# The last attention group: when its routing, its expert weight transposes and its output heads are issued

### Which function is being tuned?

```python
# layer 1: 8 (here 32) batches of 64 tokens, 16 heads of 64
xn, ln_lat = layer_norm(ctx, g1, b1), layer_norm(x, g2, b2)
q = ln_lat @ Wq;  k, v = split(concat([xn, ln_lat]) @ Wkv)
weight = where(mask, q @ k^T * scale, -max)
x = x + tanh(g_xattn) * (softmax(weight) @ v) @ Wout
# layer 2: 8 experts (D 128, F 512), top 2, capacity 320 rows for each expert and choice
logits = layer_norm(x) @ gate_w.T
top2, idx = top_k(softmax(logits), 2);  top2 = top2 / sum(top2)
pos = cumsum(onehot(idx)) - 1           # a row's place among those of its expert
disp[e, pos] = x rows;  out_e = (silu(disp @ wi_gate^T) * (disp @ wi_up^T)) @ wo^T
x = x + tanh(g_ffn) * sum over the 2 choices of top2 * out_e[pos]
```

### What does the change do?

Four things: (1) The output heads of a group are spread over all 8 halves, two in each, and in the last group over its first 4 halves, four in each. (2) In the last group, group 6's residual and routing move into halves 4 to 7, in a bank of their own (`q_bank[1]`); the first 8 heads of group 7 are all issued in half 7 and the other 8 in one piece behind the last mix. (3) Weight turns 0, 1 and 2 go into halves 1, 2 and 6 of the last group, turns 3 and 4 stand ahead of the last mix, and the splits of turns 22 and 23 follow the splits of expert 0's rows; the banks of the turns change. (4) The last mix uses `sc_bank[0]` in place of `pxb`. Beside these, the logits are read from the bank without a copy, and the layer norm statistics of g+2 are taken in two halves of the group.

```diff
@@ -44,8 +44,8 @@
-HEADS_OF_SLOT = {1: (0, 2), 2: (2, 4), 3: (4, 6), 4: (6, 8), 5: (8, 11), 6: (11, 14), 7: (14, 16)}
-HEADS_OF_SLOT_LAST = {1: (0, 4), 2: (4, 8), 3: (8, 11), 4: (11, 14), 5: (14, 16)}
+HEADS_OF_SLOT = {i: (2 * i, 2 * i + 2) for i in range(HALVES)}
+HEADS_OF_SLOT_LAST = {i: (4 * i, 4 * i + 4) for i in range(4)}
...
@@ -279,7 +278,12 @@
-        W_BANK = (sc_bank[0], q_bank[0], sc_bank[1], q_bank[1])
+        W_SLOTS = (1, 2, 6)
+        W_BANK = ((q_bank[0],) * 4 + (sc_bank[1], tr_bank, px_bank, sc_bank[0])
+                  + 3 * (q_bank[0], sc_bank[1], sc_bank[0], q_bank[1]) + (q_bank[0], sc_bank[1], px_bank, y_bank))
+        W_PARKED = 2
+        assert len(W_BANK) == len(W_TURNS)
...
@@ -303,6 +307,18 @@
             return xe_t[:, p, part, 0:512] if j == 0 else xe_t[:, p, part, 512:ROWS]
+
+        def mix_bank(v):
+
+            return LAST_MIX_BANK if isinstance(v, int) and v == LAST - 1 else px_bank
+
+        def chain_bank(n):
+
+            return q_bank[1] if isinstance(n, int) and n == NG - 2 else r_bank
+
+        def bank_used_by(t):
...
@@ -573,13 +589,13 @@
                     if ln and i == 5:
                         ln_shift(g + 2, p)
+                    if not more and i == 5:
+                        token_rstd(g - 1)
+                        number_tokens(g - 1, 1 - p)
                     if tail and i == 5:
                         count_tokens(g - 2)
                     if tail and i == 6:
                         scatter(g - 2, p, 0)
-                    if not more and i == 6:
-                        token_rstd(g - 1)
-                        number_tokens(g - 1, 1 - p)
                     if tail and i == 7:
...
@@ -718,11 +734,16 @@
+
+            def weights_round(t):
+                act.wait_ge(w_turned, t + 1)
+                e, j = W_TURNS[t]
+                act.copy(flat(ewt[e][:, j, 0]), W_BANK[t][:]).then_inc(w_hi, 1)
...
@@ -730,6 +751,8 @@
                         copy_xnt(g - 2)
+                    if not more and i == 7:
...
@@ -745,8 +768,10 @@
-                    if y and i == (7 if more else 5):
+                    if y and i == (7 if more else 3):
                         copy_y(g - 1)
+                    if not more and i in W_SLOTS:
+                        weights_round(W_SLOTS.index(i))
...
@@ -755,30 +780,26 @@
             px_round(LAST - 2, 1, HALVES - 2)
-            probs_round(LAST - 1, 1, False)
-            weights_round(0)
-            copy_xnt(NG - 2)
+            gate_ratio(NG - 2)
+            weights_round(3)
             px_round(LAST - 1, 1, HALVES - 1)
-            weights_round(1)
-            gate_ratio(NG - 2)
+            weights_round(4)
+            weights_round(5)
             copy_y(NG - 1)
-            for t in range(2, 7):
-                weights_round(t)
+            weights_round(6)
+            weights_round(7)
             copy_xnt(NG - 1)
-            weights_round(7)
             weights_round(8)
             gate_ratio(NG - 1)
             act.activation(silu_warm[:], tanhs[:, 0:1], ACT.Silu)
-            for t in range(9, 3 * E):
+            for t in range(9, 3 * E - W_PARKED):
                 weights_round(t)
             turn_round(0, 0, 0)
             turn_round(0, 0, 1)
+            for t in range(3 * E - W_PARKED, 3 * E):
+                weights_round(t)
 
             def hid_round(e, u):
...
@@ -936,9 +957,9 @@
                     pe.wait_ge(X_lo, g + 1)
-                if not early:
+                if mix_bank(v) is px_bank and not early:
                     pe.wait_ge(px_lo, v)
-                product(px_bank[:], lambda a: X[:, p, a, i % GB], lambda b: probs_t[:, i % 2, b], 512
...
@@ -999,6 +1030,8 @@
+                    if not more and i == 7:
+                        transpose_xn(g - 1, 1 - p)
...
@@ -1027,24 +1060,17 @@
-                    if not more and i == 6:
-
-                        pe.wait_ge(slot_done, g - 1)
+                    if not more and i == 4:
+
+                        pe.wait_ge(q_copied, NG * 8)
                         transpose_y(g - 1)
+                    if not more and i in W_SLOTS:
+                        turn_weights(W_SLOTS.index(i))
                     if not more and i == 7:
-                        out_heads(g, p, 0, HEADS // 4)
+                        route_logits(g - 1)
+                        out_heads(g, p, 0, HEADS // 2)
...
@@ -1062,34 +1088,31 @@
             mix(LAST - 2, NG - 1, 1, HALVES - 2, False)
             transpose_probs(LAST - 1, 1, False)
-            transpose_xn(NG - 2, 0)
-            turn_weights(0)
-            out_heads(NG - 1, 1, HEADS // 4, HEADS // 2)
-            mix(LAST - 1, NG - 1, 1, HALVES - 1, False)
-            turn_weights(1)
-            turn_weights(2)
-            route_logits(NG - 2)
-            out_heads(NG - 1, 1, HEADS // 2, 3 * HEADS // 4)
-            positions(NG - 2)
-            out_heads(NG - 1, 1, 3 * HEADS // 4, HEADS)
             turn_weights(3)
             turn_weights(4)
+            positions(NG - 2)
+            mix(LAST - 1, NG - 1, 1, HALVES - 1, False)
+            turn_weights(5)
+            out_heads(NG - 1, 1, HEADS // 2, HEADS)
+            turn_weights(6)
+            turn_weights(7)
+            transpose_y(NG - 1)
+            turn_weights(8)
+            transpose_xn(NG - 1, 1)
+            turn_weights(9)
+            route_logits(NG - 1)
             pe.wait_ge(slot_done, NG - 1)
-            transpose_y(NG - 1)
-            for t in range(5, 8):
-                turn_weights(t)
-            transpose_xn(NG - 1, 1)
-            route_logits(NG - 1)
-            turn_weights(8)
-            turn_weights(9)
+            turn_weights(10)
+            turn_weights(11)
             positions(NG - 1)
-            for t in range(10, 3 * E):
+            for t in range(12, 3 * E):
                 turn_weights(t)
             pe.wait_ge(slot_done, NG)
             turn(0, 0, 0, 1)
             turn(0, 0, 1, 1)
+            pe.wait_ge(w_lo, 3 * E - W_PARKED - 2)
             for _ in range(10):
-                pe.transpose(px_bank[:, 0:P], ident[:], ident[:])
+                pe.transpose(q_bank[1][:, 0:P], ident[:], ident[:])
...
@@ -1103,6 +1126,8 @@
+                if f == 0 and isinstance(e, int) and e == 0:
+                    pe.wait_ge(w_lo, 3 * E - W_PARKED + k + 1)
...
@@ -1127,7 +1152,7 @@
-                        pe.wait_ge(w_lo, 3 * E)
+                        pe.wait_ge(w_lo, 3 * E - W_PARKED)
...
@@ -1150,10 +1175,13 @@
         def _(dve):
+            def ln_stats_of(n, p, loads, batches):
+                dve.wait_ge(in_tok[p], loads * 48)
+                for b in batches:
+                    dve.bn_stats(stats[:, b], tok[:, p, b]).then_inc(stats_step, 1)
+
             def ln_stats(n, p, loads):
-                dve.wait_ge(in_tok[p], loads * 48)
-                for b in range(GB):
-                    dve.bn_stats(stats[:, b], tok[:, p, b]).then_inc(stats_step, 1)
+                ln_stats_of(n, p, loads, range(GB // 2, GB))
                 dve.wait_ge(stats_step, n * 2 * GB + GB)
...
@@ -1261,11 +1294,10 @@
                 dve.wait_ge(logits_done, n + 1)
-                step(dve.tensor_copy(flat(logits[:]), r_bank[:, 0:TC * E]))
                 apart(dve)
-                step(*(dve.max(top[:, c], logits[:, c]) for c in range(TC)))
+                step(*(dve.max(top[:, c], logits(n, c)) for c in range(TC)))
                 dve.tensor_tensor(gap[:], top[:, :, 1], top[:, :, 0], ALU.subtract).then_inc(gap_done, 1)
-                step(*(dve.max_index(top_i[:, c], top[:, c], logits[:, c]) for c in range(TC)))
...
@@ -1328,13 +1364,19 @@
                         residual(g - 2, p, h - 1)
+                    if not more and i == 4:
+                        residual(g - 1, 1 - p, NG // 2 - 1)
                     if not more and i == 6:
-                        residual(g - 1, 1 - p, NG // 2 - 1)
+                        token_norm(g - 1, 1 - p)
+                    if not more and i in W_SLOTS:
+                        weights_rest(W_SLOTS.index(i))
                     if not more and i == 7:
-                        token_norm(g - 1, 1 - p)
+                        route(g - 1)
+                    if ln and i == 1:
+                        ln_stats_of(g + 2, p, h + 2, range(GB // 2))
                     if ln and i == 2:
                         ln_stats(g + 2, p, h + 2)
-                    if more and i == 3:
+                    if more and i == 4:
...
@@ -1353,29 +1395,26 @@
-            def weights_rest(t):
-                e, j = W_TURNS[t]
-                rest(flat(ewt[e][:, j, 1]), W_BANK[t % 4][:], flat(ewt[e][:, j, 0]), w_hi, t + 1, w_lo)
-
+            probs_rest(LAST - 1, 1)
             px_rest(LAST - 2, 1, HALVES - 2)
-            probs_rest(LAST - 1, 1)
-            weights_rest(0)
+            weights_rest(3)
             px_rest(LAST - 1, 1, HALVES - 1)
-            route(NG - 2)
             place(NG - 2, 0)
-            weights_rest(1)
```

(79 more changed lines are left out.)

6 lines of the change are left out of this document (3 added, 3 removed).

### What did one profiled run look like?

One profiled execution on the slowest core, in us unless ns is written; L12 is line 12 of the kernel. 1 busy time (PEld: TensorE's weight loads), 2 busy tenths in 40 slices (PEclk: granted clock), 3 DMA queues, 4 the chain that ended last, 5 costly groups with the idle time before them and its releaser, 6 DMA issues.

```text
span 419.1 us, 8916 instructions
## 1 busy us (share of the span) xinstructions
PE 378.0 (90%) x2822; PEld 346.7 (83%) x2822; DVE 289.0 (69%) x803; ACT 298.1 (71%) x962; POOL 229.0 (55%) x297
## 2 busy tenths in 40 slices
PE   7988999999999999999999999887799999999800
PEld 7977788988989989989989888676699999999800
DVE  2537676778878788788776776867756566566556
ACT  3679888887888888888897867645666666666531
POOL 5434534444774764763862643634235777777771
PEclk9999999999999999999999999995999999999975
DMA  6995000032031031030030030054501112220076
GB/s 188 227 205 152 27 0 26 3 86 58 16 107 39 11 106 38 13 100 13 13 102 14 15 113 2 20 155 141 177 1 39 50 53 60 60 63 27 23 224 200
DMA packets 48293, 31.06 MB, mean 74 GB/s; under 512 B 3037, under 2 KB 45291, under 8 KB 48256
## 3 DMA queue, kind: packets, MB, share of 16 engines
q1 hardware_dynamic: 42480, 24.82, 22.6%
q0 software_dynamic: 2304, 4.20, 2.8%
q10 hardware_dynamic: 3472, 1.58, 1.3%
HBM read 18.51 MB, written 12.62 MB: 74 GB/s over the span
## 4 chain that ended last, share of the span: by engine, by line
PE 64%; DVE 9%; SPq 8%; POOL 6%; issue 5%; DMA 4%; ACT 2%; DVEq 0%; POOLq 0%
PE pxb L831 12%; PE q L831 12%; PE yb L831 11%; PE sc L922 11%; PE sc L831 7%; PE tr L931 5%; SPq L356 4%; DVE px L1174 3%; POOL probs L521 3%; SPq L328 2%; PE sc L918 1%; DVE neg_max L1216 1%; DMA y_late<-ye,row_i 1%; PE rb L1123 1%; DMA xe<-x_slots 1%
## 5 line engine op out<-in xcount | busy, mean ns | idle before, releaser
L700 ACT ACTIVATE probs<-sc,neg_max 128x128 f32<-128x128 f32 x256 | 90.5, 366 | 31.3 <-DVE neg_max L1216 29.3
L521 POOL TENSOR_TENSOR probs<-probs,rsums 128x512 f32<-128x512 f32 x64 | 66.7, 1043 | 49.6 <-DVE rsums L1221 49.4
L922 PE MATMUL sc<-XT,q 128*128 128x128 f32 x512 | 67.6, 275 | 0.0
L831 PE MATMUL pxb<-probs_t,X 128*128 128x512 f32 x192 | 60.3, 422 | 4.0 <-DVE px L1174 3.9
L922 PEld LDWEIGHTS sc<-XT,q 128*128 128x128 f32 x512 | 62.7, 193 | 0.1
L1216 DVE TENSOR_REDUCE neg_max<-sc 128x4 f32<-128x512 f32 x64 | 44.2, 691 | 22.6 <-PE sc L922 17.3
L831 PE MATMUL q<-lat_t,A 128*128 128x256 f32 x360 | 57.0, 295 | 1.1 <-DVE lat_t L1174 0.9
L831 PE MATMUL yb<-px,Bw 128*128 128x256 f32 x384 | 55.2, 285 | 0.2 <-DVE px L1174 0.2
L1174 DVE TENSOR_TENSOR probs_t<-tr,probs_t 128x512 fp32r<-128x512 f32 x64 | 43.8, 685 | 14.6 <-ACT probs_t L708 13.9
L1395 DVE TENSOR_TENSOR hid_full<-silu,q 128x320 f32<-128x320 f32 x64 | 31.1, 487 | 32.4 <-ACT silu L796 32.4
L700 ACT ACTIVATION_READ_ACCUMULATOR probs<-sc,neg_max 128x1 f32 x256 | 52.1, 203 | 0.0
(11 more groups left out here) (191 smaller groups left out, 746.2 us busy)
## 6 DMA issues: line engine op xcount, KB each, us to landing
x_slots<-empty SPq DMA_DIRECT2D x1, 2580.0 KB, 21.3
xe<-x_slots SPq DMA_DIRECT2D x8, 322.5 KB, 3.3
y_tokens<-empty SPq DMA_DIRECT2D x1, 2048.0 KB, 26.0
ew_early<-in_L_ffn_wi_gate_dram SPq DMA_DIRECT2D x5, 256.0 KB, 2.8
ew_early<-in_L_ffn_wi_up_dram SPq DMA_DIRECT2D x5, 256.0 KB, 3.2
ew_early<-in_L_ffn_wo_dram SPq DMA_DIRECT2D x5, 256.0 KB, 3.9
tok<-in_ctx_dram SPq DMA_DIRECT2D x8, 128.0 KB
tok<-in_x_dram SPq DMA_DIRECT2D x8, 128.0 KB
```

Source lines behind the costliest of these rows:

```text
L521: pool.tensor_tensor(probs[:, i % 2], probs[:, i % 2], rsums[:, i % 2].unsqueeze(2).broadcast_to((P, PAIRS, P)), ALU.mult).then_inc(norm_d ...
L700: act.activation(probs[:, r, j], sc_bank[r][:, j * P:(j + 1) * P], ACT.Exp, bias=neg_max[:, r, j:j + 1], accum_out=sums[:, r, j:j + 1]).th ...
L831: mm = pe.matmul(o, w(a), v(b), start=start and t == 0, stop=stop and t == 2, **kw)
L922: mm = pe.matmul(s[:, j], flat(q[:, p, b, h:h + 2]), XT[:, p, b], start=False, stop=j == PAIRS - 1, skip_group_check=True)
```

### How long did it take before?

| | before |
|---|---|
| median of 3 runs | 420.87 us (420.42 to 422.75) |
| profiled execution | 420.98 us |
| its span | 419.1 us |
| PE busy | 378.0 us (90%) |
| DVE busy | 289.0 us (69%) |
| ACT busy | 298.1 us (71%) |
| POOL busy | 229.0 us (55%) |
| PE busy, 60 to 240 us | 177.69 of 180 us |
| PE busy, 280 to 285 us | 2.02 of 5 us |
| granted TensorE clock, 285 to 290 us | 0.50 |

### What did the forecast say?

Up to 240 us PE was taken to bound the kernel. Gains of 1.8 + 1.0 + 0.3 + 0.3 for the clock = 3.4 us gave 417.5 us, range 415.4 to 420.0.

### Faster or slower?

The kernel now needs 0.82% more time.

The changed kernel is slower: 426.09 us (423.81 to 427.36, 11 runs) against 422.75 us (420.42 to 424.26, 11 runs) for the kernel before on the same chips. The ratio is 1.0082, 95% interval 1.0059 to 1.0104, or some 3.5 us.

The account below looks back on a forecast made before the run.

Parts of the forecast that it names:

- Even heads in the loop: First half of each looped group: two output heads fill PE's waits for the split mixed values, 1.2 us won.
- The same in the last group, 0.6 us: Last group's first half: heads fill the same hole, 0.46 us and more, counted as 0.6 us won.
- Three weight turns nearly free in the last group: Last group's halves, bound by the loop through the engines: three turns, 0.44 us of PE each, fit nearly free.
- Half 7's earlier scores (0.6 us won) against the 8 heads ahead of the last transposes (0.6 us lost): Last group's half 7: scores free of the slot wait win about 0.6 us; last heads coming 0.6 us later cancel it.
- The chain behind the last heads: Behind the last heads: group 7's norm without the scatter wait 1.0 us, no logits copy 0.3, clock 0.3, all won.
- The weight splits on VectorE, kept from becoming the limit by five turns moved away: Ahead of expert 0's rows: splits ended only 0.4 us before them; moving five turns, 3.0 us, keeps them off the limit.
- The clock as the way to a slower kernel: Routing chain and first expert at half clock: 4 to 5 us lost against 3.4 gained, 422 us.

### Why was the prediction wrong?

The forecast was 417.5 us, 3.4 us faster than the 420.87 us of the first runs; the change made the kernel 0.8% slower (426.09 against 422.75 us). The main cause of the measured outcome is that the last attention group became longer. A group runs in eight halves (a batch and 8 of the 16 heads each). Halves 0 to 6 took 29.30 us in place of 25.82, and the stretch from half 7 to the end of the last heads 17.56 in place of 14.44: 6.6 us lost. Output heads issued before their operands were there made 2.7 us of it, weight turns put into the halves 1.2 us, and the routing in half 7, where PE stood 1.90 us for the normalised rows and then ran at a lower clock, 3.1 us; 0.4 us came back, as half 6 no longer waited for group 5's slots. Groups 1 to 6 gave back 2.6 us and the routing chain behind the last heads 2.8 us, and the rest went in smaller terms, of which group 0's 1.4 us is the largest.

- **Even heads in the loop.** The forecast took PE's recorded waits, 1.2 us in five places, as the whole hole in the first half of a group, and had two heads in it fill it. The direction was right and the size too small: groups 1 to 6 took 182.16 us in place of 184.74, and with this part alone on the kernel before the time was 0.9912 of before (0.9884 to 0.9940). In group 6, halves 5 and 6 fell from 4.17 and 3.94 to 3.80 and 3.59 us, while half 0, with two heads more, rose only from 3.64 to 3.83. With the even heads alone PE's idle time in groups 1 to 6 fell from 2.29 to 0.77 us, more than the recorded waits; the other 1.2 of the 2.7 us won are time that the profile counts as busy, and what they are is open. The 182.16 us hold two more edits that nearly cancel: the statistics split over two halves gave 0.7 to 1.1 us, and something among the other small edits in the loop took 0.8 to 1.2 us (182.86 to 183.23 us in three kernels with those edits and without the split statistics, where the even heads alone took 182.03).
- **The same in the last group, 0.6 us.** This step failed. The forecast filled half 0's hole with heads, by moving group 6's output heads from halves 1 to 5 into halves 0 to 3, and did not ask what those heads read. The first four wait 0.55 us for ScalarE's copy of y, which stands at the end of its program for the previous half; the first of the second eight, now in half 2, wait 1.38 us for the split of group 6's last mixed values. With only this added to the even heads, halves 0 to 6 rose from 25.83 to 28.50 us and the ratio from 0.9912 to 0.9989 (0.9963 to 1.0016).
- **Three weight turns nearly free in the last group.** This step failed as well. It took the halves as bound by the loop through the engines, so that a turn (four transposes of expert weights, 0.44 us of PE) would fit beside it. In two of the three halves PE had no room: with four heads it was busy 3.58 of 3.58 us in half 1 and 3.80 of 3.88 in half 2, and they grew by 0.43 and 0.27 us. In half 6 PE had room (3.03 of 4.10 us), but the turn stands between the half's last wait and half 7's scores, and the half grew by 0.44 us. On the even heads the three turns made halves 0 to 6 1.14 us longer, and 0.45 us came back by the time expert 0's rows were on PE. The ratio was 0.9965 (0.9934 to 0.9996), where without them it was 0.9912.
- **Half 7's earlier scores (0.6 us won) against the 8 heads ahead of the last transposes (0.6 us lost): these cancel.** They did not. The first side was right: with the routing in the halves and no turn in half 6, half 6 took 3.43 us in place of 4.11. The other was 3.1 us in place of 0.6. The forecast overlooked that all of group 6's transpose and logits came into half 7 ahead of them, behind a norm that VectorE reaches only at 269.13 us, so PE stood 1.90 us; behind that idle time the granted clock was 0.57 and 0.58 for four microseconds. The Trainium skill, page "TensorE: Matmul & The Clock Gate", section "What's actually happening", has two levels only, 1.2 and 2.4 GHz; 0.57 and 0.58 here are stretches mostly at the lower one, which agrees. The same PE program, in an execution whose clock stayed at 1.00 behind the same wait (1.89 us), took 15.98 us there, so the clock made some 1.6 of the 3.1 us. With group 6's transposes and logits put back behind the halves the wait was gone and the stretch took 15.20 us. That kernel as a whole was no faster (ratio 1.0121, 1.0069 to 1.0173); group 0, which this edit leaves alone, took 36.02 us in its profiled execution against 33.18.
- **The chain behind the last heads.** The forecast gave 1.0 us for the scatter that no longer stands ahead of the norm, 0.3 for the logits and 0.3 for the clock. Measured: 10.97 to 9.41 us up to the last slots and 11.56 to 10.36 from there to expert 0's rows on PE, 2.8 us. The direction was right: GpSimd no longer has a scatter ahead of the variance of group 7, but waits 1.21 us for VectorE's moments. Of the 2.8 us only the 1.6 up to the slots is clear, as the second part took 11.14 to 12.26 us in three kernels with the same code there. The copy of the logits was never run alone. The clock gave nothing on the whole: over this chain the granted clock was 0.78 to 0.50 from 282 to 294 us before and 0.69 to 0.50 from 290 to 298 us in the changed kernel, which then ran at 0.60 and 0.55 from 304 to 308 us, at the first expert, where it had been 1.00. And the routing bought all this with the 3.1 us in half 7. With even and early heads and the routing in the halves, but the turns and statistics as before, the ratio was 1.0068 (1.0037 to 1.0100), against 0.9989 (0.9963 to 1.0016) without the routing.
- **The weight splits on VectorE, kept from becoming the limit by five turns moved away.** This held: those ahead of expert 0's rows ended at 302.27 us, 1.8 us ahead of expert 0's rows on PE (304.05), where before they ended 0.55 us ahead of them (300.42 and 300.97).
- **The clock as the way to a slower kernel.** It was named as the strongest way, but for the routing chain and the first expert. At the first expert it did show: the ten transposes that fill the wait there took 2.34 us in place of 1.26, after 2.59 us in which PE waited for the rows, and the stretch up to the first expert matmul took 2.77 us in place of 2.12. It is a part, not the cause.
- **Not in the sum: the statistics one half earlier.** In the loop this gives 0.7 to 1.1 us, but in group 0 VectorE stands for the load of group 2's tokens, 3.35 us in the changed kernel and 5.74 us with the split alone on the even heads, where group 0 took 35.63 us in place of 32.54. The next maximum there starts at 39.73 us, behind the statistics at 38.67. The Trainium skill, page "PSUM — Partial Sum Buffer", section "Engine vs sequencer instructions", says that the queues of ScalarE, VectorE and GpSimd are strictly first in, first out; by that rule the maxima and splits behind the statistics wait with them, and the trace agrees. Alone it moved the ratio from 0.9912 to 0.9987 (0.9964 to 1.0011), but undone in the changed kernel it left 1.0083 against 1.0082. The stretches say why: with the shorter wait of the changed kernel it costs 1.4 us in group 0 (halves 3 and 4 took 9.64 us, and 8.22 with the statistics in one piece) and gives up to 1.1 us in the loop.

What stays open: the parts (even heads, early last heads, turns, split statistics, routing), each measured on its own base, add up to more than the whole: -0.9, +0.8, +0.5, +0.8 and +0.8% make 2.0%, measured 0.8%. The intervals of the parts leave that sum some 0.75% either way, and the split statistics are one part that is worth less in the changed kernel than alone. The half-clock share of half 7 was seen in two of the three profiles that carry the same PE order there, so it is not the same in every execution; its mean worth was not measured.

### What carries over to other kernels?

Before work is moved into an earlier slot, look up what it reads and in which slot every engine produces that: here heads moved one half earlier met a copy and a split that were only then being made, and 2.7 us went. A slot whose idle time is filled is full for the next move as well; the even heads alone made the kernel 0.9% faster, and of the three transposed weights put into the last group's halves only 0.45 of 1.14 us came back. Idle time in a slot does not make a move free either: where the moved work stands ahead of the next slot's first instruction, it delays that one by its whole length (0.44 us in half 6). And a wait moved to an in-order engine's earlier slot must also be checked in the first round, where the loads have not run ahead.

### What did the runs show of the hardware that was not expected?

A wait of 1.9 us on PE in half 7 of the last group was followed by a lower granted clock in three of the four profiled kernels that have it: 0.57 and 0.58 over 4 us in the changed kernel, 0.52 and 0.63 with the weight turns and statistics as before, 0.78, 0.50 and 0.86 with four heads in place of eight. In the fourth, which has the changed kernel's PE program and the same wait (1.89 us), it stayed at 1.00, and the stretch took 15.98 us in place of 17.56.

The clock fell early in some executions: in three of the eleven profiled executions halves 0 and 1 of group 0 took 10.26 or 10.27 us in place of 8.69, at a granted clock of 0.66, 0.50 and 0.98 from 26 to 32 us in one of them. PE's program there is the same in all eleven.

And kernels with the same code for group 0 took 33.2 to 36.0 us for it. Part of that is this clock; the rest goes with VectorE's wait for group 2's tokens (3.35, 4.61 and 5.59 us in the three kernels). Their load stands on SP's queue behind two large stores of a constant (2580 and 2048 KB): in the changed kernel issuing the second store took 13.24 us and issuing the load behind it 8.25 us more, and with four heads in half 7 14.29 and 10.02 us.
